# A decoder layer: expert products in three float32r passes, expert weights split during attention

### What is the reference?

```python
x = _layernorm(x + _L0_attn_ref(x, L0_attn_slope_rate, L0_attn_w_qkv, L0_attn_w_gate, L0_attn_w_out, L0_attn_rms_weight), axis=-1)
x = _layernorm(x + _L0_xattn_ref(x, ctx_512, ctx_512, L0_xattn_Wc, L0_xattn_bc), axis=-1)
x = _layernorm(x + _L0_ffn_ref(x, L0_ffn_Wg, L0_ffn_w1, L0_ffn_w3, L0_ffn_w2), axis=-1)
...
# in _L0_ffn_ref, HIDDEN 256, INTER 704, 8 experts, the best 2 of each token weighted in combine
for e in range(NUM_EXPERTS):
    h = jax.nn.silu(x @ w1[e].T) * (x @ w3[e].T)
    out = out + combine[:, e:e + 1] * (h @ w2[e].T)
```

### What was edited?

- The weights of an expert lie in one array (wf) of 4,352 columns, in four chunks of 1,088. One expert is split in each head pair: SyncE loads a chunk, ScalarE makes the high part at the end of a step, VectorE the remainder one step later, and SyncE stores both to DRAM (wf_hi, wf_lo).
- The expert stage loads the two parts instead of the weights, into three slots instead of four (4.46 MB for an expert). Tile rows and hidden values are split too, and every product is done in three passes.
- The zero fills are cut into eight shares of 1 MB each, one of x_sorted and one of y_sorted in each head pair. The residual rows, the context keys and the cross weights are loaded at the start of attention.
- In cross attention the inverse roots of GpSimd always stand ahead of a scatter; before, they stood behind it in one step (p == TT - 1).
- The scaling of the output weights on VectorE moves from step 2 to step 3 of a pair and loses one operation.

```diff
@@ SyncE
+            def load_chunk(i, s):
+                sp.dma_start(wf_raw[s % 2][:, :], d["wf"][i][:, s * PART:(s + 1) * PART]).then_inc(s_wf[s % 2], 16)
+            def store_chunk(i, s):
+                cols = slice(s * PART, (s + 1) * PART)
+                sp.wait_ge(s_wfh, 4 * i + s + 1)
+                sp.dma_start(wf_hi[i][:, cols], wf_h[s % 2][:, :].bitcast(F32)).then_inc(s_sth[s % 2], 16)
+                sp.wait_ge(s_wfl, 4 * i + s + 1)
+                sp.dma_start(wf_lo[i][:, cols], wf_l[s % 2][:, :].bitcast(F32)).then_inc(s_stl[s % 2], 16)
+            def fill(rows, done, i):
+                share = rows.rearrange("(c p t) n -> c p t n", c=PAIRS, p=P)
+                sp.dma_start(share[i, :, :, :],
+                             zero[:, None, :].to_broadcast([P, E * TT // PAIRS, HID])).then_inc(done, 16)
+            def pair_loads(i, next1, next2):
+                store_chunk(i, 0)
+                load_chunk(i, 2)
+                if next1:
+                    sp.wait_ge(s_wasp[1], i + 1)
+                    load_wa(i + 1, 1)
+                fill(x_sorted, s_xz, i)
+                store_chunk(i, 1)
+                load_chunk(i, 3)
+                store_chunk(i, 2)
+                if next1:
+                    load_chunk(i + 1, 0)
+                if next2:
+                    sp.wait_ge(s_wasp[0], i + 2)
+                    load_wa(i + 2, 0)
+                    sp.wait_ge(s_wvsp, i + 2)
+                    load_wv(i + 2)
+                if next1:
+                    sp.wait_ge(s_wosp, i + 1)
+                    load_wo(i + 1)
+                fill(y_sorted, s_yz, i)
+                store_chunk(i, 3)
+                if next1:
+                    load_chunk(i + 1, 1)
...
             sp.dma_start(v_flat.rearrange("p (c n) -> p c n", n=P),
                          zero[:, None, 0:P].to_broadcast([P, BATCHES * GROUPS * VW // P, P])).then_inc(s_vz, 16)
-            with sp.Fori(1, PAIRS) as i:
-                load_pair(i, False)
+            load_chunk(0, 0)
+            load_chunk(0, 1)
+            sp.wait_ge(s_wasp[0], 1)
+            load_wa(1, 0)
+            sp.wait_ge(s_wvsp, 1)
+            load_wv(1)
             sp.dma_start(x_rows[:, :, :], d["x"].rearrange("(t p) n -> p t n", p=P)).then_inc(s_xr, 16)
...
-            for rows in (x_sorted, y_sorted):
-                sp.dma_start(rows.rearrange("(p t) n -> p t n", p=P),
-                             zero[:, None, :].to_broadcast([P, E * TT, HID])).then_inc(s_xz, 16)
...
+            pair_loads(0, True, True)
+            with sp.Fori(1, PAIRS - 2) as i:
+                pair_loads(i, True, True)
+            pair_loads(PAIRS - 2, True, False)
+            pair_loads(PAIRS - 1, False, False)
+            def load_expert(e):
+                for w, of in ((w_h, wf_hi), (w_l, wf_lo)):
+                    for c in range(4):
+                        cols = slice(c * PART, (c + 1) * PART)
+                        sp.dma_start(w[:, e % SLOTS, cols].bitcast(F32), of[e][:, cols]).then_inc(s_ew, 16)
+                sp.wait_ge(s_ew, 128 * (e + 1))
@@ ScalarE, at the end of each attention step
+                act.wait_ge(s_wf[par], 16 * (2 * it + s // 2 + 1))
+                if not (first and s < 2):
+                    act.wait_ge(s_sth[par], 16 * (2 * it + s // 2))
+                    act.wait_ge(s_wfl, n - 1)
+                nc.scalar.activation(wf_h[par][:, :], wf_raw[par][:, :], ACT.Copy).then_inc(s_wfh, 1)
@@ VectorE, in each attention step, for the chunk of the step before
+            def chunk_low(s, it, early):
+                dve.wait_ge(s_wfh, 4 * it + s + 1)
+                if not early:
+                    dve.wait_ge(s_stl[s % 2], 16 * (2 * it + s // 2))
+                nc.vector.tensor_tensor(wf_l[s % 2][:, :], wf_raw[s % 2][:, :], wf_h[s % 2][:, :],
+                                        ALU.subtract).then_inc(s_wfl, 1)
@@ GpSimd, in each step of cross attention
-                if p == TT - 1:
-                    scatter(p - 2)
                 if has(p + 4):
...
                 if has(p):
                     pool.wait_ge(s_m2, p + 1)
                     inv_root(rs2[:, p:p + 1], mv2[:, p, 1:2], s_e2, s_r2, p + 1, eps_ln[:, :])
-                if has(p - 2) and p != TT - 1:
+                if has(p - 2):
                     scatter(p - 2)
@@ TensorE, expert stage
-                            for k in range(KT):
-                                col = g * INTER + c * HB
-                                ins = mm(sc_all[:, 2 * c + g, 0:HB], xtT[par][:, k, :],
-                                         w13[:, bass.ds(at, 1), k, col:col + HB].rearrange("p a n -> p (a n)"),
-                                         start=(k == 0), stop=(k == KT - 1))
+                            passes = [(x, w, k) for x, w in ((xt_h, w_l), (xt_l, w_h), (xt_h, w_h)) for k in range(KT)]
+                            for n, (x, w, k) in enumerate(passes):
+                                col = k * 2 * INTER + g * INTER + c * HB
+                                ins = mm(sc_all[:, 2 * c + g, 0:HB], x[par][:, k, :],
+                                         w[:, bass.ds(at, 1), col:col + HB].rearrange("p a n -> p (a n)"),
+                                         start=(n == 0), stop=(n == len(passes) - 1))
...
-                    for k in range(ITILES):
-                        rows = P if k < ITILES - 1 else ITAIL
-                        ins = mm(ps_x[:, 0:HID], hidT[nxt][0:rows, k, :],
-                                 w2[0:rows, bass.ds(at1, 1), k, :].rearrange("p a n -> p (a n)"),
-                                 start=(k == 0), stop=(k == ITILES - 1))
+                    passes = [(x, w, k) for x, w in ((hidT_h, w_l), (hidT_l, w_h), (hidT_h, w_h))
+                              for k in range(ITILES)]
+                    for n, (x, w, k) in enumerate(passes):
+                        col = W13 + k * HID
+                        ins = mm(ps_x[:, 0:HID], x[nxt][:, k, :],
+                                 w[:, bass.ds(at1, 1), col:col + HID].rearrange("p a n -> p (a n)"),
+                                 start=(n == 0), stop=(n == len(passes) - 1))
```

More of the change, by code:

```diff
@@ L38 @@
 HB = INTER // 2
-ITAIL = INTER - (ITILES - 1) * P
-SLOTS = 4
+SLOTS = 3
+W13 = KT * 2 * INTER
+WF = W13 + ITILES * HID
+PART = WF // 4
+HPAD = ITILES * P
 MIN_TILES = 2 * T // P
@@ L68, in decoder_layer, with split_sb @@
         x_rows = sb("x_rows", [P, TT, HID])
+        splits = ExitStack()
+        def split_sb(name, dt=F32):
+            return splits.enter_context(nc.sbuf_tensor(name, [P, PART], dt))
+        wf_raw = [split_sb(f"wf_raw{i}") for i in range(2)]
+        wf_h, wf_l = [], []
+        for i in range(2):
+            wf_h.append(split_sb(f"wf_h{i}", F32R))
+            wf_l.append(split_sb(f"wf_l{i}", F32R))
+        splits.close()
+        x1T = [sb(f"x1T_{i}", [P, KT, P]) for i in range(2)]
+        prob = [sb(f"prob{i}", [P, XH, SEQ]) for i in range(2)]
+        probT = [sb(f"probT{i}", [P, 4, P]) for i in range(2)]
+        xoT = sb("xoT", [P, KT, P])
+        x2T = sb("x2T", [P, KT, P])
+        z2 = [sb(f"z2_{i}", [P, HID]) for i in range(2)]
+        xo = sb("xo", [P, HID])
         x2 = sb("x2", [P, TT, HID])
@@ L78, in decoder_layer @@
         rs1 = sb("rs1", [P, TT])
-        z2 = [sb(f"z2_{i}", [P, HID]) for i in range(2)]
         st2 = sb("st2", [P, TT, 6])
@@ L82, in decoder_layer @@
         rs2 = sb("rs2", [P, TT])
-        x1T = [sb(f"x1T_{i}", [P, KT, P]) for i in range(2)]
-        prob = [sb(f"prob{i}", [P, XH, SEQ]) for i in range(2)]
         pmax = sb("pmax", [P, XH])
         prec = sb("prec", [P, XH])
[L87 to L90, removed]
         ms = sb("ms", [P, TT])
@@ L122, in decoder_layer @@
         wrap = sb("wrap", [P, TABLE])
+        wrap2 = sb("wrap2", [P, TABLE])
         halves_of = sb("halves_of", [P, 2, MIN_TILES])
@@ L137, in decoder_layer @@
         rms_r = sb("rms_r", [P, TT])
+        wf_hi = nc.dram_tensor("wf_hi", (E, P, WF), F32, kind="Internal").ap()
+        wf_lo = nc.dram_tensor("wf_lo", (E, P, WF), F32, kind="Internal").ap()
         region = ExitStack()
@@ L173, in decoder_layer @@
         region.close()
-        xt_rows = [sb(f"xt_rows{i}", [P, HID]) for i in range(2)]
-        xtT = [sb(f"xtT{i}", [P, KT, P]) for i in range(2)]
+        xt_rows = z2
+        xt_h = [sb(f"xt_h{i}", [P, KT, P], F32R) for i in range(2)]
+        xt_l = [sb(f"xt_l{i}", [P, KT, P], F32R) for i in range(2)]
         act_h = sb("act_h", [P, INTER])
-        hid = sb("hid", [P, INTER])
-        hidT = [sb(f"hidT{i}", [P, ITILES, P]) for i in range(2)]
+        hid = sb("hid", [P, HPAD])
+        hidT_h = [sb(f"hidT_h{i}", [P, ITILES, P], F32R) for i in range(2)]
+        hidT_l = [sb(f"hidT_l{i}", [P, ITILES, P], F32R) for i in range(2)]
         y_rows = [sb(f"y_rows{i}", [P, HID]) for i in range(2)]
[L181 to L186, removed]
+        y_got = [x_rows[:, :, :],
```

(115 more changed lines are left out.)

26 lines of the change are left out of this document (10 added, 16 removed).

### What does the profiler show before the change?

How to read it: one execution, slowest core, us unless ns; L and a number is a source line. 1 busy time by engine, 2 the same in 40 slices (tenths; PEclk the granted TensorE clock), 3 DMA queues, 4 the chain that set the end, 5 groups by cost and what they waited for, 6 DMA issues and landing times.

```text
span 593.1 us, 10105 instructions
## 1 busy us (share of the span) xinstructions
PE 540.4 (91%) x3458; PEld 442.5 (75%) x3459; DVE 262.8 (44%) x579; ACT 181.7 (31%) x339; POOL 114.2 (19%) x174
## 2 busy tenths in 40 slices
PE   7999999999999999999978989588999999999940
PEld 7989899898998989889866766465666767676620
DVE  6363643626345364543458886451222222222246
ACT  4453343433334343343315434012221222122200
POOL 1030210211111120210142365620000000000064
PEclk9999999999999999999999999789999999999985
DMA  9920010201002020078998575410313322100033
GB/s 248 314 91 2 24 65 0 88 0 65 23 0 88 0 87 2 0 168 289 346 349 294 196 267 197 133 64 19 124 45 123 124 70 89 35 24 31 29 106 124
DMA packets 47319, 64.37 MB, mean 109 GB/s; under 512 B 9280, under 2 KB 39616, under 8 KB 46272
## 3 DMA queue, kind: packets, MB, share of 16 engines
q1 hardware_dynamic: 39712, 54.48, 28.9%
q10 hardware_dynamic: 6048, 5.38, 2.9%
q0 software_dynamic: 1536, 4.20, 2.2%
HBM read 36.72 MB, written 22.54 MB: 100 GB/s over the span
## 4 chain that ended last, share of the span: by engine, by line
PE 73%; DVE 10%; issue 9%; POOL 4%; DMA 2%; ACT 1%; DVEq 0%; POOLq 0%; ACTq 0%
PE ps_qkgv L1312 16%; PE ps_qkgv L1079 16%; PE ps_y L1331 9%; PE ps_qkgv L1091 8%; PE ps_y L1128 7%; PE ps_o L1113 4%; PE ps_s L1102 3%; DVE wo_s L789 2%; PE ps_s L1344 2%; PE ps_y L1285 1%; POOL y_got L651 1%; PE ps_y L1190 1%; PE ps_y L1241 1%; POOL x_sorted L628 1%; DVE pT L739 1%
## 5 line engine op out<-in xcount | busy, mean ns | idle before, releaser
L1312 PE MATMUL ps_qkgv<-w,xtT 128*128 x320 | 98.2, 460 | 1.2 <-issue 0.7
L592 POOL TENSOR_TENSOR sq_acc<-sq_acc,o_sq 128x512 f32<-128x512 f32 x32 | 47.2, 1474 | 222.9 <-ACT o_sq L434 216.4
L1312 PEld LDWEIGHTS ps_qkgv<-w,xtT 128*128 128x128 f32 x320 | 59.4, 191 | 31.2 <-issue 1.7
L1079 PE MATMUL ps_qkgv<-xh,w_l 128*128 128x512 f32 x192 | 65.2, 421 | 0.0
L1079 PE MATMUL ps_qkgv<-xh,w_h 128*128 128x512 f32 x192 | 59.5, 391 | 1.4 <-ACT w_h L396 1.4
L1331 PE MATMUL ps_y<-w,hidT 128*128 x240 | 59.1, 388 | 1.1 <-ACT hidT L544 1.1
L1079 PE MATMUL ps_qkgv<-xl,w_h 128*128 128x512 f32 x192 | 60.0, 394 | 0.0
L1017 DVE TENSOR_TENSOR hid<-act_h,ps_qkgv 128x352 f32<-128x352 f32 x40 | 20.9, 521 | 87.9 <-ACT act_h L529 87.9
L739 DVE TENSOR_TENSOR pT<-ps_s,decay 128x512 f32<-128x512 f32 x32 | 22.1, 691 | 67.0 <-PE ps_s L1102 67.0
L1331 PEld LDWEIGHTS ps_y<-w,hidT 128*128 128x128 f32 x240 | 42.5, 190 | 12.3 <-issue 8.0
L1079 PEld LDWEIGHTS ps_qkgv<-xh,w_h 128*128 128x128 f32 x192 | 36.0, 188 | 9.8 <-ACT w_h L396 1.6
(11 more groups left out here) (202 smaller groups left out, 914.1 us busy)
## 6 DMA issues: line engine op xcount, KB each, us to landing
w<-in_w SPq DMA_DIRECT2D x8, 1408.0 KB, 5.9
x_sorted<-zero SPq DMA_DIRECT2D x1, 8192.0 KB, 26.2
y_sorted<-zero SPq DMA_DIRECT2D x1, 8192.0 KB, 51.0
w_raw<-in_wa SPq DMA_DIRECT2D x16, 384.0 KB, 3.6
w<-in_w2a SPq DMA_DIRECT2D x8, 640.0 KB, 3.8
xt_rows<-x_sorted ACTq DMA_DIRECT2D x21, 128.0 KB, 2.0
y_sorted<-y_rows ACTq DMA_DIRECT2D x20, 128.0 KB, 1.8
wv_raw<-in_wv SPq DMA_DIRECT2D x8, 256.0 KB, 2.9
```

Source lines behind the costliest of these rows:

```text
L592: nc.gpsimd.tensor_tensor(half, half, o_sq[s % 2][:, :], ALU.add).then_inc(s_sqa, 1)
L1079: ins = mm(bank[:, :], w[:, k, which, :], x[:, k, toks], start=(i == 0), stop=(i == len(passes) - 1))
L1312: ins = mm(sc_all[:, 2 * c + g, 0:HB], xtT[par][:, k, :], w13[:, bass.ds(at, 1), k, col:col + HB].rearrange("p a n -> p (a n)"), start=(k ...
```

### How fast was the old version?

| what | us |
|---|---|
| median of three runs | 596.41 |
| profiled execution, its own time | 594.93 |
| profiled execution, span | 593.1 |
| TensorE busy in the span | 540.4 |
| one steady head pair (181.97 to 218.07 us) | 36.10 |
| in it: TensorE, VectorE, ScalarE, GpSimd busy | 35.46, 17.13, 13.59, 5.99 |
| cross attention and routing (301 to 396 us) | 95.0 |
| expert stage (396.5 to 571.5 us) | 175.0 |
| in it: TensorE, VectorE, ScalarE busy | 171.53, 39.15, 36.97 |
| last gathers, sums and norm (571.5 to 593 us) | 21.5 |

### What happened to the run time?

The kernel now needs 1.2% more time.

The changed kernel has a median of 603.65 us over four runs (601.99 to 604.30) beside 595.91 us for the kernel before, also over four. The ratio is 1.0119 with a 95% interval of 1.0089 to 1.0150: it is slower by 1.2%. The profiled execution took 601.99 us, with a span of 599.6 us where the kernel before had 593.1 us.

A forecast was written before the change was run, and what follows sets the result against it. The prediction took the expert stage, and a head pair in attention, to be bound by TensorE. From 596.4 us it took 30 (expert stage) and 2 (roots), and added 7 (pair stalls) and 19 (start): 590 us, range 575 to 606.

The forecast's parts named there:

- Three passes save 30 us in the expert stage: Expert stage: three float32r passes replace float32 products, at 0.16 us per 352-column product; 1.5 us less for each of 20 tiles.
- The start loses 19 us: Start of attention: TensorE loses about 10 us at the first chunk, another 8 to 10 us at the second chunk pair.
- Steady pairs stall by 7 us in all: Attention head pairs: about 10 MB per pair in one queue, 29 of 36 us; 1 us of stall for a pair.
- The roots save 2 us: Cross attention: the inverse root now precedes a scatter instead of standing behind a whole one on the chain; saves about 2 us.
- The way to the slower side that the prediction named: Attention: chunks behind each 1 MB fill come 3 us late in every pair, the start loses 24 us; gives 609 us.

### Why was the prediction wrong?

The main cause of the measured outcome is the start of attention: ScalarE waited 24.6 us for weight chunks that stood in the load queue behind zero fills and context keys. TensorE, which it feeds, stood idle for 17.7 us more than before and worked 6.6 us longer on the same instructions, at a lower clock. The kernel lost 24.25 us there, which is more than the 23.68 us that the expert stage gained. With the first chunks ahead of the fills, and the keys, residual rows and cross weights spread over later pairs, the whole kernel moved the same bytes and took 588.62 us, a ratio of 0.9839 to the kernel before instead of 1.0119.

The prediction was 590 us, faster; the time of 603.65 us lies in its range of 575 to 606 us, but on the other side of the kernel before. Its terms:

- *Three passes save 30 us in the expert stage.* Right in mechanism, too large: 23.68 us. The output product was as forecast (2.15 us, from 2.79), but the hidden product took 4.10 us and not 3.85, which is 0.17 us for each of 24 products of 352 columns, where the prediction had estimated 0.16. A tile of 8.55 us should have come down to about 7.05; it took 7.13 or, about every second one, up to 7.48, and why those are longer was not traced. The hidden product of the first tile took 5.70 us; the granted clock was 0.70 while it ran. The Trainium skill, FP8 and Floating Point Precision, section TensorE Precision Notes, says that true FP32 takes four passes through the array. The trace comes close at 256 columns, with 0.465 us for a float32 product (2.79 / 6) against 0.119 us in float32r (2.15 / 18), 3.9 times, and less so at 352, with 0.593 us (4.74 / 8) against 0.171 us (4.10 / 24), 3.5 times. So three passes won 23% of the output product but only 14% of the hidden one.
- *The start loses 19 us.* Too small: 24.25 us. The waits were foreseen well: TensorE was to lose about 10 us at the first chunk and 8 to 10 us at the second pair of chunks, behind the keys, and it stood idle for 10.00 us and then for 3.71 and 4.41 us, 8.1 us together. What the prediction left out is the clock: behind each of these waits the granted clock was 0.50 for 2.7 to 4.3 us, and the same 228 instructions were busy for 43.78 instead of 37.18 us, 6.6 us more. The waits are also not separate prices: with the first chunks ahead of the fills alone ScalarE's wait of 12.30 us went away and its next one grew from 7.36 to 19.55 us. What counts is when the last of the delayed chunks lands. The Trainium skill, DMA: Bandwidth & Descriptors, section Queues, rings and completion order, says that descriptors on each DMA engine are consumed in ring order. The trace agrees: the fill of the value buffer, issued at 13.36 us, took 15.6 us to land, and the first chunk, issued behind it at 18.83 us, took 11.5 us and landed after it.
- *Steady pairs stall by 7 us in all.* They lost 1.39 us over six pairs. ScalarE still waited 22 us for chunks after the first pair (46.6 us in all, less 24.6), but TensorE's idle time in the six pairs was 3.71 us, where it had been 3.86 us before.
- *The roots save 2 us.* The last scatter came 1.1 us earlier, counted from the first row maximum of cross attention (78.10 instead of 79.19 us), and all of cross attention gained 0.13 us.
- *No term for the end of attention.* It lost 3.73 us, as the scaling of the output weights, now in step 3, stands ahead of a remainder that TensorE waits for in the last pair. With the scaling back in step 2 in that pair, on top of both load orders, the time fell by another 3.7 us, to 584.90 us.

The step that failed is the sizing of two terms in the sum "596.4 - 30 - 2 + 7 + 19". The expert saving was 6.3 us too large, as the price of a 352-column product was estimated from one of 256 columns in attention and the slow first tile was left out. The start was priced by its waits alone and came 5.3 us too cheap, as the slower clock behind them, 6.6 us, had no term. Of the rest, the roots were 1.9 us off, the end of attention (3.7 us) was missing and the tail took 0.9 us more; the steady pairs gave 5.6 us back, without which the forecast would have been further off. The way to the slower side that the prediction named, a start that loses 24 us and 3 us for every pair, had the start's size right, by luck, as it had no slower clock in it, and the pairs wrong.

### What carries over to other kernels?

When work is hung onto an engine that feeds the critical one, and it waits for a transfer, price the landing of that transfer by what stands ahead of it in its queue at the start, where the queue is full, and not by the bandwidth of a steady round. Add to a wait of TensorE what its slower clock behind the wait costs: here 6.6 us on top of 18.1 us. In one queue the order is the lever: two reorderings without a byte less turned a loss of 1.2% into a gain of 1.6%; moving the first chunks ahead gained nothing alone, and much once the keys were out of the way. Work that fits into the slack of every round can still be in the way in the last one, where the following work waits for it directly.

### What did the runs show of the hardware?

- The DMA engines moved up to 430 GB/s, in slices of 1.25 us, where chunk loads, chunk stores and a fill were in the queue together (48 to 62 us in the changed kernel), against 350 GB/s where the zero fills at the start passed (13 to 22 us) and 65 to 136 GB/s where the context keys passed (34 to 45 us).
- Waiting costs clock as well. From 12 to 62 us the mean granted clock was 0.86 in the changed kernel and 0.93 with both load orders, where the kernel before had 1.00; these are means over stretches at the two levels, 1.2 and 2.4 GHz. After an idle time of 10.00 us it was 0.50 from 32.5 to 36.0 us. After the gap of 3.24 us at the end of attention the products started at 0.63 us for two and came back to 0.40 us about 3 us later.
